# Scores three units ahead, rows of maxima sent a unit sooner, and a copy moved from ScalarE to VectorE

## The diff under test

In units 6, 7, 9 and 10 five pairs of scores are made in place of four, the extra one ahead of the weighing. From unit 11 on the scores and maxima are therefore three units ahead in place of two, and unit 29 has none left. The maxima are turned and sent a unit sooner from there on: unit 10 turns those of unit 11 and, at its end, of unit 12, and a later unit u turns those of u + 2. Up to unit 10 SyncE issues the rows ahead of the next query tile, and behind it from unit 11 on. The first FFN chunk's high rows in unit 30 are copied by VectorE, in front of its low rows, and no longer by ScalarE.

```diff
--- before.py
+++ after.py
@@ -118,12 +118,20 @@
 
 
 HEAD = 2
+GROWING = (6, 7, 9, 10)
+GROWN = GROWING[-1]
+
+
+def turned_early(u):
+
+    return u + 1 if u <= GROWN else u + 2
 
 
 def scored_in(u):
 
-    first = PAIRS * (u + HEAD)
-    return [divmod(n, PAIRS) for n in range(first, min(first + PAIRS, PAIRS * UNITS * B))]
+    first = PAIRS * (u + HEAD) + sum(v < u for v in GROWING)
+    last = PAIRS * (u + HEAD + 1) + sum(v <= u for v in GROWING)
+    return [divmod(n, PAIRS) for n in range(first, min(last, PAIRS * UNITS * B))]
 
 
 def x_loaded(b):
@@ -412,10 +420,12 @@
                     place_maxima(1)
                     sp.wait_ge(keys_done, 2)
                     load_k(1)
+                if 0 < u <= GROWN:
+                    place_maxima(u + 1)
                 if u + 4 < ALL:
                     pass_q(u + 4)
-                if 0 < u < ALL - 1:
-                    place_maxima(u + 1)
+                if GROWN < u < ALL - 2:
+                    place_maxima(u + 2)
                 if k == 0 and b >= 2:
                     store_x1(b - 2)
                 if k == 2 and last:
@@ -441,6 +451,9 @@
                         load_weights(n)
                     else:
                         copy_weights(n)
+                if u == GROWN:
+                    place_maxima(u + 2)
+
             def next_x(b, k):
                 if k == 1:
                     if b >= 2:
@@ -790,6 +803,7 @@
                 u = UNITS * b + k
                 norming = not last and b is not NORMS
                 started, scored = u > 0, scored_in(u)
+                extra, scored = scored[:-PAIRS], scored[-PAIRS:]
 
                 if last and k == 2:
 
@@ -797,8 +811,10 @@
                     dve.wait_ge(low_maxed, len(MAXED))
                     waited(dve, dve_passed)
                     dve.tensor_reduce(low_col[:, :], low_table[:, :], AX.X, ALU.max).then_inc(flag_step, 1)
-                if u + 1 < ALL:
-                    maxima_rows(u + 1)
+                for v, t in extra:
+                    maxima(v, t)
+                if turned_early(u) < ALL:
+                    maxima_rows(turned_early(u))
                 for v, t in scored[0:2]:
                     maxima(v, t)
                 if started:
@@ -809,7 +825,11 @@
                     divide(u - 1, (k - 1) % UNITS, 1)
                 for ahead, t in moments_in(b, k):
                     batch_moments(ahead, t, t == 0)
-                for v, t in scored[2:]:
+                for v, t in scored[2:3]:
+                    maxima(v, t)
+                if u == GROWN:
+                    maxima_rows(u + 2)
+                for v, t in scored[3:]:
                     maxima(v, t)
                 if u in MAXED:
                     largest_low_word(MAXED[u])
@@ -828,6 +848,10 @@
                 if t == 0:
                     dve.wait_ge(x_normed, ST * B)
                 tile_moments(c_ln, t, ST * B + CT * c + t, t)
+
+            def rows_high(c, m, slot):
+                dve.wait_ge(c_turned, 2 * c + m + 1)
+                dve.tensor_copy(xt_hi[:, 2 * m:2 * m + 2, :], gu_ps[slot][:, :, :]).then_inc(c_hi_done, 1)
 
             def rows_low(c, m, slot):
 
@@ -902,9 +926,13 @@
                         dve.wait_ge(tanh_done, 1)
                         dve.tensor_scalar(down_gate[:, :], down_row[:, :], tgates[:, 1:2], None, ALU.mult).then_inc(scales_done, 1)
                     if b == LAST and k == 2:
+                        for v in range(ALL - UNITS, ALL):
+                            dve.wait_ge(q_in[v % QSLOTS], 64 * (v // QSLOTS + 1))
+                        rows_high(0, 0, 1)
                         rows_low(0, 0, 1)
                         dve.wait_ge(flag_turned, 1)
                         dve.tensor_reduce(low_flag[:, :], tr_ps[0:1, 0:P], AX.X, ALU.max).then_inc(flag_done, 1)
+                        rows_high(0, 1, 0)
                         rows_low(0, 1, 0)
             invert(UNITS * B - 1)
             for g in range(UG):
@@ -980,10 +1008,6 @@
             pass_first_low(UNITS - 1)
             copy_queries(1, 0)
 
-            def rows_high(c, m, slot):
-                act.wait_ge(c_turned, 2 * c + m + 1)
-                act.activation(xt_hi[:, 2 * m:2 * m + 2, :], gu_ps[slot][:, :, :], ACT.Copy).then_inc(c_hi_done, 1)
-
             def step(b, k, first, last):
                 u = UNITS * b + k
                 started = not (first and k == 0)
@@ -1000,18 +1024,12 @@
                     copy_output(u - 1)
                 exponents(u, 2, started)
                 exponents(u, 3, started)
-                if last and k == 2:
-                    for v in range(ALL - UNITS, ALL):
-                        act.wait_ge(q_in[v % QSLOTS], 64 * (v // QSLOTS + 1))
-                    rows_high(0, 0, 1)
                 exponents(u, 4, started)
                 exponents(u, 5, started)
                 exponents(u, 6, started)
                 if first and k == 0:
                     copy_queries(1, 1)
                 exponents(u, 7, started)
-                if last and k == 2:
-                    rows_high(0, 1, 0)
 
             for k in range(UNITS):
                 step(0, k, True, False)
@@ -1171,10 +1189,13 @@
                 norming = not last and b is not NORMS
                 started = u > 0
                 scored = scored_in(u)
-                early = u + 1
+                extra, scored = scored[:-PAIRS], scored[-PAIRS:]
+                early = turned_early(u)
                 before = (b, k - 1) if k else (b - 1, UNITS - 1)
                 shifted(b, k, 0, started)
                 shifted(b, k, 1, started)
+                for v, t in extra:
+                    scores(v, t)
                 if started:
                     for tt in range(TT):
                         weigh(*before, tt, u > 1)
@@ -1224,6 +1245,9 @@
                 if first and k == 0:
                     pe.wait_ge(m_copied, 2)
                     turn_queries(1, 1)
+                if u == GROWN:
+                    pe.wait_ge(o_normed, u)
+                    turn_maxima(u + 2)
                 if scored:
                     scores(*scored[-2])
                 if last and k == 2:
@@ -1239,6 +1263,8 @@
                     scores(*scored[-1])
                 if norming and k >= 2:
                     pe.wait_ge(o_normed, u)
+                    if u == GROWN:
+                        pe.wait_ge(m_copied, u + 3)
                     turn_queries(b + 2, k - 2)
                 if between:
                     between(3)
```

## The computation

```python
def _L0_xattn_ref(q, k, v):                      # H, KV = 32, 8
    qh = q.reshape(B, S, KV, G, D).transpose(0, 2, 3, 1, 4)
    kh = k.reshape(B, S, KV, D).transpose(0, 2, 1, 3)
    vh = v.reshape(B, S, KV, D).transpose(0, 2, 1, 3)
    scores = jnp.einsum('bkgsd,bktd->bkgst', qh, kh) / math.sqrt(D)
    weights = jax.nn.softmax(scores, axis=-1)
    out = jnp.einsum('bkgst,bktd->bkgsd', weights, vh)
    return out.transpose(0, 3, 1, 2, 4).reshape(B, S, E)
...
def _L0_ffn_ref(x, gate_w, up_w, down_w, gate_s, up_s, down_s):
    g = jnp.einsum('th,ih->ti', xf, gate_w) * gate_s
    u = jnp.einsum('th,ih->ti', xf, up_w) * up_s
    out = jnp.einsum('ti,hi->th', jax.nn.silu(g) * u, down_w) * down_s
...
# x: (8, 256, 512), ctx_512: (8, 256, 128), F = 1408
x = x + jnp.tanh(g_xattn[0]) * _L0_xattn_ref(_layernorm(x), ctx_512, ctx_512)
x = x + jnp.tanh(g_ffn[0]) * _L0_ffn_ref(_layernorm(x), ...)
return x
```

## The kernel as it stood

| | before |
|---|---|
| median of 3 runs | 524.97 us (522.12 to 528.41) |
| the profiled execution | 523.68 us, span 521.9 us |
| attention, about | 25 to 264 us of the span |
| FFN, about | 264 us to the end |
| TensorE matmuls busy | 491.2 us (94%) |
| VectorE busy | 340.2 us (65%) |
| ScalarE busy | 252.6 us (48%) |
| GpSimd busy | 233.3 us (45%) |
| mean granted TensorE clock | 0.982 |

### Its profile

The page is one execution under the profiler, slowest core; times in us unless marked ns, Lnnn a source line. Parts: engine busy times, 40 slices in busy tenths (PEclk is TensorE's granted clock), DMA queues, the critical chain, the costliest instruction groups (busy, mean ns, idle before and its releaser), DMA issues.

```text
span 521.9 us, 7851 instructions
## 1 busy us (share of the span) xinstructions
PE 491.2 (94%) x2663; PEld 355.3 (68%) x2663; DVE 340.2 (65%) x542; ACT 252.6 (48%) x457; POOL 233.3 (45%) x245
## 2 busy tenths in 40 slices
PE   4999988999999999989999999999999999999994
PEld 4865564665656656555567888888888888888883
DVE  6777885978898789897615267643776347543224
ACT  1176766877887888877742223222232222322220
POOL 6647444937565665522304531445225251261222
PEclk9998998999999999997999999999999999999998
DMA  6866767898988868871303020131001200021002
GB/s 169 164 170 176 209 156 217 213 236 219 252 241 210 223 179 234 230 202 61 100 27 122 0 82 0 40 121 47 33 0 60 100 0 0 0 90 73 1 0 84
DMA packets 39698, 61.85 MB, mean 119 GB/s; under 512 B 4640, under 2 KB 24688, under 8 KB 39152
## 3 DMA queue, kind: packets, MB, share of 16 engines
q1 hardware_dynamic: 38240, 59.58, 41.7%
q10 hardware_dynamic: 1424, 1.84, 1.6%
HBM read 35.40 MB, written 17.04 MB: 100 GB/s over the span
## 4 chain that ended last, share of the span: by engine, by line
PE 68%; DVE 19%; DMA 7%; issue 2%; SPq 2%; ACT 1%; POOL 0%; DVEq 0%; ACTq 0%; POOLq 0%
PE gu_ps L1270 29%; PE acc_ps L1292 16%; DVE negmax L717 13%; PE o_ps L1112 7%; PE t_ps L1098 6%; DMA q_st<-m_rows 6%; PE s_ps L1081 5%; PE gu_ps L1283 2%; DVE stats L701 2%; PE tr_ps L1087 1%; DVE attn L730 1%; SPq L354 1%; PE tr_ps L1120 1%; DMA q_st<-qt_parts 1%; DVE low_table L740 1%
## 5 line engine op out<-in xcount | busy, mean ns | idle before, releaser
L934 ACT ACTIVATE probs<-t_ps 128x512 f32<-128x512 f32 x256 | 147.8, 597 | 38.1 <-PE t_ps L1098 25.8
L717 DVE TENSOR_REDUCE negmax<-s_ps 128x4 f32<-128x1024 f32 x128 | 150.3, 1216 | 6.6 <-PE s_ps L1081 3.3
L1270 PE MATMUL gu_ps<-xt_hi,w_sb 128*128 128x512 f32 x328 | 129.7, 395 | 0.4 <-DVE hid L862 0.4
L1270 PE MATMUL gu_ps<-xt_lo,w_sb 128*128 128x512 f32 x328 | 129.5, 395 | 0.0
L656 POOL TENSOR_TENSOR hid_lo<-hid,hid_hi 128x512 fp32r<-128x512 f32 x44 | 57.1, 1297 | 138.2 <-ACT hid_hi L1032 120.0
L1098 PE MATMUL t_ps<-q_st,keys 68*128 68x512 f32 x256 | 109.3, 445 | 8.7 <-DMA q_st<-m_rows 6.8
L857 DVE SCALAR_TENSOR_TENSOR silu<-th,gu_ps 128x512 f32<-128x512 f32 x44 | 30.2, 687 | 99.5 <-ACT th L1024 99.5
L1081 PE MATMUL s_ps<-keys,q_st 65*128 65x256 f32 x512 | 83.3, 285 | 1.4 <-DMA q_st<-qt_parts 0.6
L1081 PEld LDWEIGHTS s_ps<-keys,q_st 65*128 65x128 f32 x512 | 78.3, 190 | 8.2 <-DVE negmax L717 2.5
L1024 ACT ACTIVATE th<-gu_ps,half_gs 128x512 f32<-128x512 f32 x44 | 30.2, 687 | 101.4 <-PE gu_ps L1270 88.8
L1270 PEld LDWEIGHTS gu_ps<-xt_hi,w_sb 128*128 128x128 f32 x328 | 61.6, 188 | 16.2 <-issue 0.8
(11 more groups left out here) (83 smaller groups left out, 452.2 us busy)
## 6 DMA issues: line engine op xcount, KB each, us to landing
q_st<-qt_parts SPq DMA_DIRECT2D x120, 128.0 KB, 4.4
w_scratch<-weights SPq DMA_DIRECT2D x16, 528.0 KB, 4.8
w_sb<-w_scratch SPq DMA_DIRECT2D x16, 528.0 KB, 5.5
x_scratch<-x_ring SPq DMA_DIRECT2D x8, 512.0 KB, 3.4
c_res<-x_scratch SPq DMA_DIRECT2D x4, 1024.0 KB, 5.2
out<-y_sb SPq DMA_DIRECT2D x16, 256.0 KB, 2.0
x_ring<-x SPq DMA_DIRECT2D x7, 512.0 KB, 5.6
k_raw<-ctx_t SPq DMA_DIRECT2D x28, 128.0 KB, 2.9
```

The lines of the kernel that those rows point to most:

```text
L717: dve.tensor_reduce(negmax[u % 2][:, 4 * t:4 * t + 4], s_ps[t % 2][:, :, :], AX.X, ALU.max, negate=True).then_inc(max_done, 1)
L934: act.activation(probs[n % PSLOTS][:, :], t_ps[j % 2][:, :], ACT.Exp, scale=RSCALE).then_inc(exp_done, 1)
L1270: mm = pe.matmul(gu_ps[slot][:, half, :], as_kind(w[:, k, i * P:(i + 1) * P]), as_kind(part[:, k, :]), start=(k == 0 and part is xt_hi), s ...
```

## Measured

The kernel now needs 1.8% more time.

| | before | after |
|---|---|---|
| median | 524.31 us (4 runs) | 534.54 us (4 runs, 532.86 to 536.44) |
| ratio to before | 1 | 1.0184, 95% interval 1.0128 to 1.0240 |
| span of the profiled execution | 521.9 us | 533.0 us |
| mean granted TensorE clock | 0.982 | 0.965 |

The account below looks back on a forecast made before the run. TensorE was taken to set the attention part's pace, VectorE close behind, broken by the transfer of maxima's rows; FFN stays. Gains 2.5 + 3.7 + 1 + 1 less 2.5 give 5.7 us, from 525 to 519 us, range 514.5 to 524.

Parts of the forecast that it names:

- The gain by rows sent sooner: From unit 11 on, rows sent a unit sooner end the transfer wait: 2.5 us back in units 11 to 26.
- the long wait before unit 28: A 1.73 us wait, then clock 0.74; two units took 9.48 and 8.99 us, not about 7.4 each: 3.7 us back.
- the 6.8 us of waits that I started from: TensorE's idle time before the shifted scores, put down by the page to the small transfer of the maxima's rows.
- the two sets of four units that I set side by side: Attention part: four units without transfer waits took 28.03 us, four with one 29.66 us.
- the two copies leave ScalarE in unit 30: Unit 30: two copies of turned rows, 1.02 us each, leave ScalarE, on which TensorE waited: about 1 us gained.
- Unit 29 loses its scores, about 1 us: Unit 29: without its scores about 1 us is gained, since ScalarE's exponents then bind it.
- my sum: Whole kernel: 2.5 + 3.7 + 1 + 1 - 2.5 = 5.7 us gained, from 525 to about 519 us.
- The four extra pairs, for which I took 2.5 us: Units 6, 7, 9 and 10: extra scores, each with a 1.22 us VectorE reduction, partly filling idle time; cost 2.5 us.

## Afterwards

### Why the prediction was wrong

I had forecast 519 us, a gain of 5.7 us; measured were 534.54 us beside 524.31 us. The main cause: the change gave TensorE new idle time in three places, and with it its granted clock fell from 2.4 to 1.2 GHz for a good part of the work behind. In unit 10 TensorE waited 1.00 and 1.15 us around a second turning of maxima, before unit 31 it waited 1.95 us for a flag, and in unit 29, left without scores, it stood idle in gaps of up to 0.60 us. Shown by filling these places alone: with matmuls of no use put into them, and nothing else altered, the changed kernel took 523.86 us, a ratio of 1.0040 to before in place of 1.0184. By the ratios that is 7.5 us (1.44% of 522.5 us, the median of before beside that run). In the traces, with each unit counted from its weighing to that of the next, units 10, 11, 29, 30 and 31 shrank together by 8.1 us, from 50.17 to 42.10 us, and all stood at a clock of 1.00.

The Trainium skill, page "TensorE: Matmul & The Clock Gate", section "HAM oscillation — how this bites in real kernels", tells of a kernel in which each wait of TensorE for data lets its clock fall, so that the next work starts at half rate. The trace agrees for unit 31, at 0.63 behind a wait of 1.95 us and at 1.00 once the wait was filled, and not for every wait: behind one of 1.80 us in unit 2 the changed kernel stayed at 1.00.

Point by point:

- **The gain by rows sent sooner was about right, its working in part by luck.** I had put 2.5 us on units 11 to 26 and 3.7 us on the long wait before unit 28. Units 27 and 28 fell from 18.47 to 14.70 us, 3.8 us, and units 12 to 26 from 108.5 to 106.9 us, 1.7 us. Of the 6.8 us of waits that I started from only 3.0 us, 1.73 of them before unit 28, stood in units 12 to 28; and the two sets of four units that I set side by side, 29.66 and 28.03 us, have one wait of 0.4 us for the rows each. With the rows sent as before but scores still three units ahead, units 12 to 28 took 125.5 us, with 121.6 us in the change: 4.0 us come from the rows. Whether the scores' lead by itself gave anything is not shown, since with neither the stretch took 127.0 us in one trace and 125.8 us in another.
- **The step that failed most: the two copies leave ScalarE in unit 30, "about 1 us" gained.** I costed the copies on the engine that lost them and not on the one that got them. On VectorE a copy of 1.21 us and the low part of 1.23 us now stand ahead of a reduction of 0.27 us, the flag that TensorE reads before it may enter the FFN code. TensorE waited 1.95 us and ran unit 31 at a clock of 0.63: 12.12 us in place of 8.41 us. With the flag reduced ahead of the copies and nothing else changed the kernel took 529.34 us, and units 29 to 31 went from 30.6 to 25.6 us. The same copies put into the kernel before, alone, made it slower by 0.87% (527.21 us).
- **"Unit 29 loses its scores, about 1 us" failed too.** Unit 29 took 7.66 us, with 7.33 us before. TensorE was busy in it for 5.95 us and waited on ScalarE's exponents and on VectorE, and unit 30 then ran at 0.82. With the flag out of the way units 29 to 31 still took 25.6 us, 2.0 us more than before, and the first weighing of unit 30 still 3.64 us in place of 1.92 us. Work taken from an engine that is not what binds the stretch gained nothing, and it cost clock.
- **The second turning of maxima in unit 10 was missing from my sum.** It waits for VectorE's division (1.00 us), then TensorE waits until VectorE has split the turned maxima (1.15 us), and unit 11 ran at 0.76. Units 10 and 11 took 19.6 us; with the rows sent as before, which does without that turning, they took 15.7 us. These 3.9 us are all that sending sooner gives back later, so without it the kernel took about the same, 534.22 us.
- **The four extra pairs, for which I took 2.5 us,** cost more in these traces. They stand in units 5 to 9 by this count. The five kernels with full extra pairs took 43.1 to 46.5 us there, 44.9 us on average, and the two without them 40.7 and 41.9 us: 3.6 us apart, and 5.8 us between the change and before. With the extra reductions cut to 8 of 256 columns the stretch took 40.9 us, which points to the reductions on VectorE, while that whole kernel, 532.88 us, can't be told from the change by its ratio (1.0170).

Of the change's 10 us some 2 us are left once the idle places are filled (1.0040, an interval that just includes no difference): the waits and the extra pairs on one side and some 4 to 5.5 us of gain on the other cancel nearly. Two things stay open. How much of the clock's loss in time, and not only in single traces, belongs to each place is not known, since all three were filled in one kernel. And the wait of 1.80 us in unit 2 is new as well: it stands in all five kernels that issue the rows ahead of the next query tile up to unit 10, and in none with the old order; what that order costs was not measured by itself.

### What to carry to other kernels

Before work is moved to an engine that looks idle, look at what that engine hands out next, and to whom: a small result that another engine waits for belongs ahead of the large copies. Price a wait of TensorE by the work behind it as well, since here 1.95 us of waiting made the next unit 3.7 us longer. When a schedule is shifted by a unit, cost the unit in which the shift is made and the one that is left empty, not only the steady part between.

### What the runs showed of the hardware

- Waits of 1 to 2 us could be enough for TensorE's clock to fall: groups of 16 weighing matmuls took 3.64 us in place of 1.92 us behind waits of 1.95 us (unit 30) and of 1.00 and 1.15 us (unit 10). A unit with no wait over 0.61 us, but with TensorE busy for only 6.3 of its 8.0 us, was followed by the same 3.64 us (unit 29, with the flag out of the way).
- It is not certain to fall, nor at one point: behind the same wait of 1.80 us in unit 2, in five kernels alike up to there, it fell in three executions and stayed at 1.00 in two. And in the kernel with the rows sent as before, a wait of 1.95 us before unit 31 was followed by a pair of matmuls at their full-rate 0.70 us, and unit 31 took 9.96 us at a mean clock of 0.83, not 12.12 us at 0.63.
- Matmuls whose result nobody reads, put into waits that would be there anyway, are worth time: 18 of the 26 used here stood in waits of 1.00, 1.15 and 1.95 us, the other eight in the gaps of unit 29, and the ratio to before fell from 1.0184 to 1.0040, some 7.5 us.
